# V projections moved ahead of Q's last transposes, maximum scores ordered by key chunk

### What does this kernel compute?

```python
def block(x):                      # 16 heads of 16, on layernorm(x)
    q, k, v = heads(x @ Wq.T + bq), heads(x @ Wk.T + bk), heads(x @ Wv.T + bv)
    q = (q / norm(q) + query_embedding) * softplus(temperature)
    h = softmax(q @ k.T / sqrt(16)) @ v      # 2048 x 2048 scores per head
    gates = softmax(h @ Wr.T + br), top 3 of 15; sw = softmax(h @ Ws.T + bs)
    return (h * sum(masked gates)) @ Wp.T + bp

x = x + 0.5 * block(layernorm(x))
x = x + recurrent(layernorm(x))
x = x + 0.5 * block(layernorm(x))
```

### Which lines change?

The V projections leave the ring and run on PE after the last K columns, ahead of the transposes of Q's last chunk; ACT copies them between its reads of K and of Q. The first head group's maximum scores go by key chunk (outermost), and the ring starts with three K chunks and one Q chunk loaded; the fourth K chunk is waited for at element 48, the other Q chunks at element 64. Stores to DRAM write the four leading and the two remaining operand rows as they are read later (768 KB in three DMAs in place of 384 KB in one, for each 128 columns of a chunk), so a load of rows takes 2 DMAs for two sets of heads and a block in place of 8 or 4. In a batch's first call POOL no longer adds the output bias into x chunk by chunk: x is loaded from DRAM again, and one sum over all of x comes after V's bias, in both calls.

```diff
@@ -42,16 +42,15 @@
 LN_EPS, RMS_EPS = 1e-5, 1e-6
 LEAD = 5
 MT_LAG = 8
-Q_PART = (0, 0, 1, 1, 0, 2)
-K_PART = (0, 1, 0, 1, 2, 0)
-NPROD = len(Q_PART)
-LEADING = 4
+LEADING, REST = 4, 2
 SHIFT = 2
 LOW = HPG // 2
 VE = HD + 1
 E_BANK, O_BANK, M_BANK = 0, 4, 5
 M_BANKS = 3
 LN_SET, LN_EXP_SET = 5, 6
+Q_SLOT = (1, 2, 0)
+K_SLOT = (0, 1, 2)
 class Steps:
...
@@ -96,8 +97,8 @@
     def tile_of(tile):
         p, low = divmod(tile, 2)
-        h, r = divmod(p, TPC * C)
-        qt, kc = divmod(r, C)
+        kc, r = divmod(p, TPC * LOW)
+        h, qt = divmod(r, TPC)
         return h + (0 if low else LOW), qt, kc
     def lead_rows(h):
...
@@ -205,8 +206,10 @@
         ps = ctx.enter_context(nc.psum_tensor("ps", [P, 8, CH], F32))
-        k_scr = nc.dram_tensor("k_scr", [3, D, S], BF16, kind="Internal").ap()
-        q_scr = nc.dram_tensor("q_scr", [3, D, S], BF16, kind="Internal").ap()
+        k_lead = nc.dram_tensor("k_lead", [D, LEADING, S], BF16, kind="Internal").ap()
+        q_lead = nc.dram_tensor("q_lead", [D, LEADING, S], BF16, kind="Internal").ap()
+        k_rest = nc.dram_tensor("k_rest", [D, REST, S], BF16, kind="Internal").ap()
+        q_rest = nc.dram_tensor("q_rest", [D, REST, S], BF16, kind="Internal").ap()
         consts_in = sem("consts_in")
...
@@ -290,39 +294,48 @@
             ]:
                 sp.dma_start(dst, src).then_inc(consts_in, 16)
-            def load_rows(op, scr, parts, hg, t0, t1, loaded):
-
-                for r in range(NPROD):
-                    for pair in range(2):
-                        row = 64 * pair + HD * (r % LEADING)
-                        first = block_of(hg, r // LEADING)
-                        head = (hg * HPG + pair * LOW) * HD
-                        sp.dma_start(
-                            op[row:row + HD, first:first + LOW * S].rearrange("d (h t) -> d h t", h=LOW)[:, :, t0:t1],
-                            scr[parts[r], head:head + LOW * HD, t0:t1].rearrange("(h d) t -> d h t", h=LOW),
-                        ).then_inc(loaded, 16)
+            def load_rows(op, scr, count, hg, rest, t0, t1, loaded):
+                first = block_of(hg, rest)
+                for pair in range(2):
+                    head = (hg * HPG + pair * LOW) * HD
+                    sp.dma_start(op[64 * pair:64 * pair + count * HD, first:first + LOW * S]
+                                 .rearrange("r (h t) -> r h t", h=LOW)[:, :, t0:t1],
+                                 scr[head:head + LOW * HD, :, t0:t1].rearrange("(h d) r t -> (d r) h t", h=LOW))\
+                      .then_inc(loaded, 16)
+
+            def load_k(hg, t0, t1, loaded):
+                load_rows(k6, k_lead, LEADING, hg, 0, t0, t1, loaded)
+                load_rows(k6, k_rest, REST, hg, 1, t0, t1, loaded)
+
+            def load_q(hg, t0, t1, loaded):
+                load_rows(q6, q_lead, LEADING, hg, 0, t0, t1, loaded)
+                load_rows(q6, q_rest, REST, hg, 1, t0, t1, loaded)
             def load_operands(hg):
-                load_rows(k6, k_scr, K_PART, hg, 0, S, ops_loaded)
-                load_rows(q6, q_scr, Q_PART, hg, 0, S, ops_loaded)
-
-            def ffn(s):
+                load_k(hg, 0, S, ops_loaded)
+                load_q(hg, 0, S, ops_loaded)
+
+            def ffn(b, s, layer):
                 def store_q(c):
                     for kt in range(KIN):
                         sp.wait_ge(q_parts, s * KIN * C + KIN * c + kt + 1)
-                        sp.dma_start(q_scr[:, kt * P:(kt + 1) * P, c * CH:(c + 1) * CH].rearrange("r p t -> p r t"),
-                                     qst[:, kt, :, :]).then_inc(q_stored[kt], 16)
+                        rows, at = slice(kt * P, (kt + 1) * P), slice(c * CH, (c + 1) * CH)
+                        for part in range(2):
+                            sp.dma_start(q_lead[rows, 2 * part:2 * part + 2, at],
+                                         qst[:, kt, Q_SLOT[part]:Q_SLOT[part] + 1, :].broadcast_to([P, 2, CH]))\
+                              .then_inc(q_stored[kt], 16)
+                        sp.dma_start(q_rest[rows, :, at], qst[:, kt, 0:2, :]).then_inc(q_stored[kt], 16)
                 def load_k0(c):
                     for stored in k_stored:
-                        sp.wait_ge(stored, (s * C + c + 1) * 16)
-                    load_rows(k6, k_scr, K_PART, 0, c * CH, (c + 1) * CH, k0_loaded)
-
-                def load_q0(c):
+                        sp.wait_ge(stored, (s * C + c + 1) * STORED)
+                    load_k(0, c * CH, (c + 1) * CH, k0_loaded if c < C - 1 else k0_rest)
+
+                def load_q0(c0, c1, loaded):
                     for stored in q_stored:
-                        sp.wait_ge(stored, (s * C + c + 1) * 16)
-                    load_rows(q6, q_scr, Q_PART, 0, c * CH, (c + 1) * CH, q0_loaded if c < C - 1 else q0_rest)
+                        sp.wait_ge(stored, (s * C + c1) * STORED)
+                    load_q(0, c0 * CH, c1 * CH, loaded)
                 for c in range(C):
                     if c >= 1:
...
@@ -334,14 +347,23 @@
                             sp.wait_ge(k_late, s + 1)
                         else:
                             sp.wait_ge(k_parts, s * (KIN * C - 1) + KIN * c + kt + 1)
-                        sp.dma_start(k_scr[:, kt * P:(kt + 1) * P, c * CH:(c + 1) * CH].rearrange("r p t -> p r t"),
-                                     kst[:, kt, :, :]).then_inc(k_stored[kt], 16)
-                    if c >= 1:
-                        load_q0(c - 1)
+                        rows, at = slice(kt * P, (kt + 1) * P), slice(c * CH, (c + 1) * CH)
+                        for half in range(2):
+                            sp.dma_start(k_lead[rows, 2 * half:2 * half + 2, at], kst[:, kt, 0:2, :])\
+                              .then_inc(k_stored[kt], 16)
+                        sp.dma_start(k_rest[rows, :, at], kst[:, kt, 0:3:2, :]).then_inc(k_stored[kt], 16)
+                    if c == 1:
+                        load_q0(0, 1, q0_loaded)
                 load_k0(C - 1)
                 store_q(C - 1)
-                load_q0(C - 1)
+                load_q0(1, C, q0_rest)
                 load_operands(1)
+                if layer == 0:
+                    xb = io["x"][bass.ds(b, 1), :, :].rearrange("o (t p) d -> p (o t) d", p=P)
+                    for c in range(C):
+                        sp.wait_ge(x_out[c], (b + 1) * 16)
+                        sp.dma_start(x_res[:, c * TPC:(c + 1) * TPC, :], xb[:, c * TPC:(c + 1) * TPC, :])\
+                          .then_inc(x_again[c], 16)
                 def load_mrow(ch):
...
@@ -396,14 +418,6 @@
             def ffn(b, s, layer):
                 for c in range(C):
-                    if layer == 0:
-
-
-                        gp.wait_ge(xn_ready, s * C + c + 1)
-                        gp.wait_ge(x_out[c], (b + 1) * 16)
-                        rows = slice(c * TPC, (c + 1) * TPC)
-                        gp.tensor_tensor(x_res[:, rows, :], x_next[:, rows, :],
-                                         bp[:, :].unsqueeze(1).broadcast_to([P, TPC, D]), ALU.add).then_inc(x_moved, 1)
                     for a in range(KIN - (c == C - 1)):
                         gp.wait_ge(k_read, s * KIN * C + KIN * c + a + 1)
...
@@ -414,14 +428,7 @@
                         pool.wait(gp, b)
                         gp.tensor_tensor(kst[:, a, 2, :], kf[:, a, :], kst[:, a, 1, :], ALU.subtract)\
                           .then_inc(k_parts, 1)
-                if layer == 1:
-
-                    gp.wait_ge(xn_ready, (s + 1) * C)
-                    gp.tensor_tensor(x_res[:, :, :], x_res[:, :, :],
-                                     bp[:, :].unsqueeze(1).broadcast_to([P, KT, D]), ALU.add).then_inc(bp_added, 1)
-                    gp.wait_ge(xt_ps, (s + 1) * KIN * C)
-                else:
-                    gp.wait_ge(x_moved, (b + 1) * C)
+                gp.wait_ge(xt_ps, (s + 1) * KIN * C)
                 waited(gp)
                 gp.memset(v_all[:, :, :, HD:VE], 1.0).then_inc(v_ones, 1)
                 for c in range(C):
...
@@ -430,6 +437,13 @@
                     rows = v_all[:, c * TPC:(c + 1) * TPC, :, 0:HD]
                     bias = bv[:, :].rearrange("p (h d) -> p h d", h=H).unsqueeze(1).broadcast_to([P, TPC, H, HD])
                     gp.tensor_tensor(rows, rows, bias, ALU.add).then_inc(v_ready, 1)
+                if layer == 0:
+                    for c in range(C):
+                        gp.wait_ge(x_again[c], (b + 1) * 16)
+                gp.wait_ge(v_ready, (s + 1) * C)
+                waited(gp)
+                gp.tensor_tensor(x_res[:, :, :], x_res[:, :, :],
+                                 bp[:, :].unsqueeze(1).broadcast_to([P, KT, D]), ALU.add).then_inc(bp_added, 1)
             with gp.Fori(0, B) as b:
                 pool.n = 0
...
@@ -492,16 +506,15 @@
                         transposed(s * C + c + 1, xt_ps, xt_sb, xn_t, c + 1)
                     act.wait_ge(q_ss, s * C + c + 1)
```

(75 more changed lines are left out.)

### What did one profiled run look like?

The page is one execution under the profiler, slowest core; times in us unless marked ns, Lnnn a source line. Parts: engine busy times, 40 slices in busy tenths (PEclk is TensorE's granted clock), DMA queues, the critical chain, the costliest instruction groups (busy, mean ns, idle before and its releaser), DMA issues.

```text
span 7691.5 us, 121535 instructions
## 1 busy us (share of the span) xinstructions
PE 6988.5 (91%) x46976; PEld 2463.3 (32%) x46976; DVE 6459.1 (84%) x11991; ACT 4729.7 (61%) x5823; POOL 411.4 (5%) x268
## 2 busy tenths in 40 slices
PE   5999888999699988899979998799997999879998
PEld 2222352222322245222332224522233222452222
DVE  6999658997799965899779995589977999558996
ACT  2777533777277753477727775347772777525776
POOL 2000010000200001000020000100002000010000
PEclk7999997999699999799969999879996999988999
DMA  4110011110311001111031100111103110011110
GB/s 103 16 19 1 1 34 33 18 18 12 77 18 18 1 1 38 30 18 18 12 77 18 18 1 1 42 25 18 18 13 77 18 18 1 1 49 18 18 18 23
DMA packets 142614, 184.10 MB, mean 24 GB/s; under 512 B 26176, under 2 KB 123328, under 8 KB 142016
## 3 DMA queue, kind: packets, MB, share of 16 engines
q1 hardware_dynamic: 142016, 176.10, 11.7%
HBM read 116.23 MB, written 58.72 MB: 23 GB/s over the span
## 4 chain that ended last, share of the span: by engine, by line
DVE 74%; PE 18%; issue 4%; ACT 3%; SPq 1%; DMA 0%; DVEq 0%; PEldq 0%; ACTq 0%
DVE pmax L793 62%; PE ps L1102 3%; PE ps L1051 3%; PE ps L1281 3%; PE ps L1133 3%; ACT work L513 2%; PE ps L1113 2%; DVE st_words L747 2%; PE ps L1144 1%; SPq L300 1%; PE ps L1220 1%; PE ps L1044 1%; DVE x_res L857 1%; PE ps L1201 1%; DVE st_words L750 1%
## 5 line engine op out<-in xcount | busy, mean ns | idle before, releaser
L793 DVE TENSOR_REDUCE pmax<-ps 128x1 f32<-128x512 f32 x8192 | 5096.5, 684 | 310.5 <-PE ps L1133 265.9
L513 ACT ACTIVATE work<-ps 128x1024 f32<-128x1024 f32 x4096 | 3995.9, 1021 | 1237.9 <-PE ps L1113 1225.8
L1113 PE MATMUL ps<-work,k 64*128 64x512 bf16 (+1 forms) x16384 | 3200.4, 380 | 5.9
L1133 PE MATMUL ps<-k,work 64*128 64x512 bf16 x8192 | 2899.3, 402 | 212.9 <-DVE pmax L793 107.5
L1144 PE MATMUL ps<-work 128*32 128x512 f32 x16384 | 2182.1, 605 | 4.8 <-ACT work L513 4.8
L1113 PEld LDWEIGHTS ps<-work,k 64*128 64x128 bf16 (+1 forms) x16384 | 964.3, 94 | 2093.6 <-ACT work L513 1581.0
L1133 PEld LDWEIGHTS ps<-k,work 64*128 64x128 bf16 x8192 | 746.7, 94 | 1564.0 <-DVE pmax L793 1150.6
L1144 PEld LDWEIGHTS ps<-work 128*32 128x32 f32 x16384 | 322.5, 108 | 510.8 <-issue 494.5
L811 DVE RECIPROCAL rden<-ps 128x16 f32<-128x16 f32 x128 | 32.4, 253 | 426.5 <-PE ps L1201 425.4
L503 ACT COPY work<-ps 128x512 f32<-128x512 f32 x64 | 37.5, 586 | 566.7 <-PE ps L1102 566.7
L1102 PE MATMUL ps<-wv,work 128*128 128x256 f32 x512 | 265.4, 674 | 0.0
(11 more groups left out here) (141 smaller groups left out, 3920.7 us busy)
## 6 DMA issues: line engine op xcount, KB each, us to landing
k<-k_scr SPq DMA_DIRECT2D x288, 128.0 KB, 6.0
work<-q_scr SPq DMA_DIRECT2D x288, 128.0 KB, 11.9
k_scr<-work SPq DMA_DIRECT2D x64, 384.0 KB, 2.6
q_scr<-work SPq DMA_DIRECT2D x64, 384.0 KB, 2.6
k<-k_scr SPq DMA_DIRECT2D x384, 32.0 KB, 1.8
work<-q_scr SPq DMA_DIRECT2D x384, 32.0 KB, 1.8
work<-in_x SPq DMA_DIRECT2D x20, 512.0 KB, 5.3
out<-x_res SPq DMA_DIRECT2D x16, 512.0 KB, 3.2
```

What stands on the lines that cost most here:

```text
L513: act.activation(prob[:, g % 2, 2 * half:2 * half + 2, :], ps[:, E_BANK + 2 * half:E_BANK + 2 * half + 2, :], ACT.Exp)\
L793: ve.tensor_reduce(pmax[:, at:at + 1], ps[:, bank, :], AX.X, ALU.max).then_inc(max_free, 1)
L1113: return pe.matmul(ps[:, E_BANK + 2 * (h % LOW) + h // LOW, :], k6[rows, at_k:at_k + P], q6[rows, at_q:at_q + CH], start=not rest, stop=bo ...
L1133: pe.matmul(ps[:, bank, :], q6[lead_rows(h), at_q:at_q + P], k6[lead_rows(h), at_k:at_k + CH], start=True, stop=True).then_inc(max_ready, 1)
```

### What were the times without the change?

| | |
|---|---|
| time, median of 3 (lowest to highest) | 7,692.15 us (7,690.74 to 7,695.28) |
| profiled execution: its own time, its span | 7,693.33 us, 7,691.5 us |
| PE / DVE / ACT / POOL busy | 6988.5 / 6459.1 / 4729.7 / 411.4 us |
| mean granted clock of the span (1 = 2.4 GHz) | 0.924 |
| chain that ended last, by engine | DVE 74%, PE 18%, issue 4%, ACT 3% |

### Did it help?

New time over old: 0.9698, so faster.

The changed kernel takes 7,459.6 us (7,457.53 to 7,461.35, four runs) against 7,691.44 us for the kernel before on the same chip. The ratio is 0.9698, with a 95% interval of 0.9682 to 0.9715: 232 us less, or 29 us for each of the eight calls. The profiled execution took 7,459.92 us, with a span of 7,458.0 us and a mean granted clock of 0.944. (The calls that the prediction names "feed-forward" are the calls of the attention block.)

The account below looks back on a forecast made before the run. PE, held by V's matmuls in the ring of maximum scores, was taken to keep DVE waiting. Ring, earlier opening and POOL's sum, less loads, gave about 26 us per call, times 8 calls 208 us: 7,484 us, range 7,425 to 7,570.

Parts of the forecast that it names:

- The price of V in its new place: Ahead of Q's last transposes: V's 64 matmul records should take 14.4 us at the higher clock, ending at 2027 us.
- The strongest way to the other side: Clock stays 1.2 GHz, V takes 32 us, second group's loads queue another 12 us: about 7,720 us; slower given 0.03.
- the reason given: Start of the ring: opens about 2 to 3 us earlier because the last key chunk is no longer waited for.
- the 1 to 2 us allowed for them: Cost for doubled store bytes and second head group's loads, which must land about 26 us earlier: 1 to 2 us.
- The term for the ring: 64 maximum-score elements without V matmuls between them: 16 x (3.93 - 2.49) = 23 us less per call.
- the gain expected from moving POOL's sum: Preparation, between K's parts: DVE operations that slowed beside POOL's sum should save perhaps 1 to 2 us more.

### Why was the prediction right, and where it missed?

**The main cause is that V's matmuls no longer stand in the ring of maximum scores,** the stretch behind each call's preparation where PE makes tiles of scores and DVE reduces each to a column. With nothing but V moved ahead of Q's last transposes, the kernel took 7,541.33 us, 1.90% less than before; with nothing but V put back into the ring of the changed kernel it took 7,619.02 us, 159 us more. In the trace, the stretch from the ring's first reduction to the end of the 65th went from 63.7 to 39.3 us in every call. The prediction said that PE, not DVE, set the ring's pace there because V held it for 2.00 us after every fourth element, and that is what the traces show.

**The price of V in its new place was right.** The forecast took 14.4 us for 64 records from the like-shaped Q projection; they took 13.98 us in the timeline. They follow the K columns without a gap, in a stretch with a granted clock of 0.92, where PE had been busy with the K columns right before: one record is 379 ns long there. In the ring, at a granted clock of 0.50, the 1.2 GHz level, it was 634 ns for most. The strongest way to the other side, V at the 1.2 GHz level and loads that queue, did not come about.

**The ring opened when forecast, but the reason given holds in only half of the calls.** It was said to open 2 to 3 us earlier because PE no longer waits for the last key chunk. From the last addition of Q's bias to the first reduction it takes 24.5 us in place of 27.4 in a batch's first call, and 33.1 in place of 35.8 in its second. With PE made to wait for all keys again, the first calls opened after 27.5 us: there the reason holds. The second calls still opened after 33.1 us, because a subtraction on Q's last part, held for 9.3 us beside POOL's sum, came last; in them the right number came with the wrong reason. The time of that kernel was the same, 7,461.13 us, so of itself the later wait brought nothing here. The loads of the second head group did not hold the ring, although the DMA share in it rose from 0.43 to 0.87; the 1 to 2 us allowed for them were not needed.

**The term for the ring was a little too small.** 16 x (3.93 - 2.49) = 23 us was worked out from the pace of DVE in the main loop, 2.48 us for four elements. Alone in the ring it is 38.28 / 16 = 2.39 us. The stretch measured 24.4 us less (63.7 to 39.3 us); the 2099.6 us that the prediction took for the end of 64 elements is the end of the 65th. Over eight calls the difference is 11 of the 24 us by which the time came out below the forecast of 7,484 us (the gain was 232 us, not 208). Added up over all calls, the profiled executions differ by 195 us in the ring, 22 us in its opening, 18 us between the additions of Q's bias and 9 us between the calls, and 11 us are given back behind the ring. That the total came so near is in part luck: the gain expected from moving POOL's sum (below) and the cost allowed for the loads were of like size, and neither came.

**The step that failed is the gain from POOL's sum.** Taking it out of K's parts was said to save 1 to 2 us a call. With the sum put back the kernel took 7,459.30 us, the same as with it moved. A batch's first call did prepare faster: from the first addition of Q's bias to that of the fourth chunk it took 44.4 us in place of 49.8, and 49.8 us again with the sum put back. But the sum over all of x, 8.8 us, then ran beside the casts of the maxima's parts, and one of them lasted 5.3 to 7.6 us in place of 1.66. In the second call it held a multiplication of Q for 9.2 us before, and holds the cast of Q's last part for 8.9 us now (in the last batch the subtraction behind that cast, for 9.3 us). The collision was moved, not removed. With the sum held back by one semaphore until only reductions from PSUM run beside it, the kernel took 7,406.06 us, 54 us less.

The Trainium skill has this behaviour on the page "SBUF — State Buffer", section "SBUF: two separate sides": VectorE and GpSimd share one pair of SBUF ports, and between a GpSimd instruction and a VectorE one that needs the pair (in a two-port mode, or with two SBUF inputs against a GpSimd instruction that reads SBUF) whoever starts first keeps it for the whole instruction while the other is fully blocked. The traces agree: the cast that began at 2004.8 beside a sum of 2003.55 to 2012.35 us ended right after it. By the section "Who interferes with whom" of the same page, a VectorE instruction with at most one SBUF input and outside the two-port modes does not contend; here 15 reductions from PSUM started beside the 8.81 us sum, one every 0.60 us.

**The rest of the gain.** Moving V alone gave 146 us. Adding the row stores, the order by key chunk and the wait for a single Q chunk, with the sum and the wait for all keys left as they were, gave about 45 us more (7,497.69 us): the path from DVE's last part of K to the ring fell from 13.3 to 8.1 us, and in it SP issues 4 loads where it issued 24. The later wait for the last key chunk gave another 38 us while the sum stayed where it was (7,497.69 to 7,459.30 us). With the sum moved it gave nothing (7,461.13 us with the wait for all keys put back), because the time won in front of the ring was lost at the cast behind it in the first calls, and in the second calls the sum itself opened the ring late. How the 45 us divide among stores, order and Q's wait was not tried.

### What carries over to other kernels?

When an engine that sets the pace waits for matmuls of other work between its own, look for a stretch where PE is idle and the clock is high: 64 records that cost 24 us inside a ring cost 13.98 us of PE's time in front of it, much of it beside other work. When a long operation of POOL is moved, read in the timeline which DVE operation it will run beside: next to reductions from PSUM it cost nothing, next to one cast of 8 columns up to 7.6 us. And a wait may be worth 38 us or nothing, depending on what stands behind it, so parts of a change are to be tried together as well as alone.

### What did the runs show of the hardware that was not expected?

- A DVE cast of 0.17 us on 128 x 8 elements lasted 7.64 us: it began 1.2 us after POOL's sum of 8.80 us and ended with it. In the four first calls such a cast took 5.35, 7.64, 7.02 and 6.68 us, each time the rest of the sum. A subtraction of 128 x 8 with two SBUF inputs was held in the same way, for 8.4 us, with V back in the ring.
- POOL's V bias, 2.2 to 2.6 us for 128 x 1024 elements, made single DVE operations last 2.3 to 2.7 us each when it ran beside Q's last scaling and K's last part (0.43 to 0.69 us otherwise). Before the change it ran in the ring, beside reductions from PSUM that kept their 0.68 to 0.69 us; only its last piece, 2.17 us, met a cast of the maxima's parts, which took 1.66 us.
- SP's time to issue a load grew less than the load: 24 loads of 32 KB took about 0.42 us each, and 4 loads of twice to four times the bytes about 0.6 us each. Fewer and larger loads shortened the path in front of the ring, although the bytes written to DRAM went from 58.72 to 109.05 MB.
